# Work moved from VectorE to ScalarE, GpSimd and PSUM, and a new order of the matrix exponentials, in a fused Mamba and mixture-of-experts kernel

### What is the reference?

```python
h = layernorm(x) * (1 + ca) + sa                  # mod = silu(c) @ wmod gives sa, ca, ga, sb, cb, gb
# attn: Mamba. W_in, causal conv, silu; B, C, dt; the scan over 16 states; * silu(gate) @ W_out; layernorm
dA = exp(dt * A);  hs = hs * dA + (dt * x) * B;  y = sum_n(hs * C) + x * D
x = x + ga * attn(h)
h = layernorm(x) * (1 + cb) + sb
# ffn
xn = layernorm(h) * ln_g + ln_b
abel = gelu(xn @ aw1 + ab1) @ aw2 + ab2           # 1024 hidden
w = softmax(top_2(xn @ gate_w + gate_b))          # of 6 experts
moe = sum_e w_e * (gelu(xn @ ew1_e + eb1_e) @ ew2_e + eb2_e)      # 512 hidden each
nonabel = moe @ expm(G0) @ expm(G1) @ expm(G2) @ expm(G3)         # four 256x256 generators
gate = sigmoid(concat(abel, nonabel) @ gc_w + gc_b)
x = x + gb * (h + abel * (1 - gate) + nonabel * gate)
```

### What was edited?

- Exponentials: units of the schedule are sorted so that from the third round on each generator runs a round behind the one before it. The second round is a transpose of the square and no longer a product, the last transpose of each generator is gone, and fill ends in slot 16 (before: 17). The chain has one transpose, three products, and then a transpose with a product of one column; it runs in slots 17 to 21 (before: four products, 18 to 21).
- Polynomial: of the five VectorE operations that a generator had in round 3, one stays there. The other four (parts B and C) stand in slot -8 (B0, C0, B1) and in slots 0 to 2. Part L, before in the slots of the second round, stands in slots -8 and -3.
- Layernorm normalisations: from VectorE to ScalarE, with a shift made on GpSimd, except the front's first and the back's last.
- `xnl`, for all chunks but the last, and the rank products of the router: from VectorE to GpSimd. The first hidden product now waits for `xnh` alone, and for `xnl` where it is read.
- `h1l` on GpSimd stands before the slot's addition to y, and no longer after it.
- B and C: ScalarE writes the first bf16 part directly, and the lower parts are worked out in `misc`; the gate's tanh goes to `misc` instead of `th`.

```diff
-        ROUNDS = [("P", 1, 0, 2, "a"), ("P", 0, 1, 3, "a"), ("P", 3, 1, 3, "v"), ("T", 3, 3, 1, "a"), ("P", 1, 3, 0, "v")]
+        ROUNDS = [("P", 1, 0, 2, "a"), ("T", 2, 2, 3, "a"), ("P", 3, 1, 3, "v"), ("T", 3, 3, 1, "a"), ("P", 1, 3, 0, "v")]
         for _ in range(SQUARINGS):
             ROUNDS += [("T", 0, 0, 1, "a"), ("P", 1, 0, 0, "a")]
-        ROUNDS += [("T", 0, 0, 1, "a")]
         NR = len(ROUNDS)
+        UNITS = sorted([(rd, i) for rd in range(NR) for i in range(NROT)], key=lambda u: (u[0] + (u[1] if u[0] > 1 else 0), u[1]))
+        WITH_ONE = [xb[:, :, :], res[:, :, :], y[:, 1, :, :], dtx[:, 1, :, :]]
+        POLYS = {-8: ["L0", "L1", "L2", "B0", "C0", "B1"], -3: ["L3"], 0: ["C1", "B2"], 1: ["C2", "B3"], 2: ["C3"]}
+        def unit_done(rd, i):
+            return UNITS.index((rd, i)) + 1
...
-        UNITS = [(rd, i) for rd in range(NR) for i in range(NROT)]
-        FILL, CHAIN = {}, {NS + 2 + j: (j,) for j in range(NROT)}
+            return (s_ex_v if by == "v" else s_ex_a), sum(ROUNDS[r][4] == by for r, _ in UNITS[:unit_done(rd, i)])
...
+        FILL, CHAIN = {}, {NS + 1 + j: (j,) for j in range(NROT + 1)}
+        TURNED = [xm(0, 1), xm(1, 1)]
+        N_CHAIN = NROT + 2
         left = list(UNITS)
-        for slot, count in [(-11, 2), (-10, 2), (-3, 1), (-2, 1), (-1, 2)] \
-                + [(slot, 3 if slot % 3 else 2) for slot in range(NS + 2)]:
+        for slot, count in [(-11, 2), (-10, 1), (-6, 1), (-3, 2), (-2, 2), (-1, 1)] \
+                + [(slot, 3 if slot % 3 else 2) for slot in range(NS + 1)]:
             FILL[slot], left = FILL.get(slot, []) + left[:count], left[count:]
         assert not left
...
+            def shift(mv, rs, nm, ready, value, read, reads, done):
+                g.wait_ge(ready, value)
+                wait(g, read, reads)
+                for t in range(NT):
+                    G.tensor_scalar(nm[:, t:t + 1], mv[:, t, 0:1], rs[:, t:t + 1], -1.0, ALU.mult, ALU.mult).then_inc(done, 1)
...
+            def router_ranks(m):
+                g.wait_ge(s_rt, 4 * m + 2)
+                G.tensor_tensor(rk[:], rk[:], before[:].unsqueeze(1).to_broadcast([P, NT, NE, NE]), ALU.mult).then_inc(s_rk, 1)
+                G.tensor_tensor(rk2[:], rk2[:], after[:].unsqueeze(1).to_broadcast([P, NT, NE, NE]), ALU.mult).then_inc(s_rk, 1)
+                g.wait_ge(s_rk, 3 * m + 2)
+                G.tensor_tensor(rk[:], rk[:], rk2[:], ALU.add).then_inc(s_rk, 1)
...
+                    if n == 4 and b < NC - 1:
+                        shift(mv_b, rs_b, nm_b, s_b_rstd, 6 * b + 6, s_b_hat, NT * b, s_b_nm)
+                if n == 3 and f is not None and f > 0:
+                    g.wait_ge(s_h1, 2 * f + 2)
+                    wait(g, s_g_pe, f - 1)
+                    G.tensor_tensor(h1l[:, f % 2, :, :], th[:], h1h[:, f % 2, :, :], ALU.subtract).then_inc(s_h1l, 1)
+                if m is not None and m < NC - 1 and q == 0:
+                    g.wait_ge(s_xn, 4 * m + 4)
+                    wait(g, s_hid, PAIRS * m)
+                    G.tensor_tensor(xnl, xnT[:], xnh, ALU.subtract).then_inc(s_xnl, 1)
+                if m is not None and q == 2:
+                    router_ranks(m)
                 if sc is not None and slot < STEPS - 1:
                     i = NS * sc + n
...
                         g.wait_ge(s_y, i)
                     G.tensor_tensor(y[:, sc % 2, :, :], y[:, sc % 2, :, :], product(i), ALU.add).then_inc(s_y, 1)
-                if n == 3 and f is not None and f > 0:
-                    g.wait_ge(s_h1, 2 * f + 2)
...
+            def turn(bank, src):
+                for kr in range(KD):
+                    for kc in range(KD):
+                        last = TR(bank[:, kc * D + kr * P:kc * D + (kr + 1) * P], src[:, kr, kc * P:(kc + 1) * P], ident[:])
+                return last
             def chain_round(j):
+                bank = ep[j % 2]
                 if j == 0:
                     for i in range(NROT):
                         pe.wait_ge(*round_taken(NR - 1, i))
-                    pe.wait_ge(s_rot0, 3)
+                    turn(bank, xm(0, 0)).then_inc(s_v_pe, 1)
+                    return
+                pe.wait_ge(s_v_ev, j)
+                rows_t = TURNED[(j - 1) % 2]
+                if j < NROT:
+                    for mm in range(KD):
+                        for k in range(KD):
+                            last = M(bank[:, mm * D:(mm + 1) * D], xm(j, 0)[:, k, mm * P:(mm + 1) * P], rows_t[:, k, :],
+                                     start=(k == 0), stop=(k == KD - 1))
+                else:
+                    turn(bank, rows_t)
                     pe.wait_ge(s_ld_ffn, N_LD_FFN)
-                else:
-                    pe.wait_ge(s_v_ev, 2 * j)
-                for mm in range(KD):
-                    for k in range(KD):
-                        last = M(ep[mm][:, 0:D1], xm(NROT - 1 - j, 1)[:, k, mm * P:(mm + 1) * P], rot_tmp[j % 2][:, k, :],
-                                 start=(k == 0), stop=(k == KD - 1))
-                    last.then_inc(s_v_pe, 1)
+                    for mm in range(KD):
+                        for k in range(KD):
+                            last = M(ep[1][:, mm:mm + 1], rows_t[:, k, mm * P:(mm + 1) * P], rot[:, k, D:D1],
+                                     start=(k == 0), stop=(k == KD - 1))
+                last.then_inc(s_v_pe, 1)
             def spread(g):
...
-                    pe.wait_ge(s_xn, 4 * m + 4)
-                    pe.wait_ge(s_v_ev, 2 * NROT)
+                    pe.wait_ge(s_xn, 4 * m + 2)
+                    pe.wait_ge(s_v_ev, N_CHAIN)
...
+            def normalise_back(b):
+                act.wait_ge(s_b_nm, NT * b + NT)
+                wait(act, s_x_t, b)
+                for t in range(NT):
+                    A(xb[:, t, :], res[:, t, :], ACT.Identity, bias=nm_b[:, t:t + 1], scale=rs_b[:, t:t + 1]).then_inc(s_b_hat, 1)
...
                 for j in chain_at(slot):
-                    for mm in range(KD):
-                        act.wait_ge(s_v_pe, 2 * j + mm + 1)
-                        if j > 0:
-                            act.wait_ge(s_v_pe, 2 * j + 2)
-                        elif mm == 0:
-                            act.wait_ge(s_aw, 3)
-                        A(rot_tmp[(j + 1) % 2][:, mm, :], ep[mm][:, 0:D1], ACT.Copy).then_inc(s_v_ev, 1)
+                    act.wait_ge(s_v_pe, j + 1)
+                    done = ep[j % 2][:].rearrange("p (k c) -> p k c", k=KD)
+                    if j < NROT:
+                        A(TURNED[j % 2], done, ACT.Copy).then_inc(s_v_ev, 1)
+                    else:
+                        A(rot[:, :, 0:D], done, ACT.Copy).then_inc(s_v_ev, 1)
+                        A(rot[:, :, D:D1], ep[1][:, 0:KD].unsqueeze(2), ACT.Copy).then_inc(s_v_ev, 1)
...
                 if n == 12 and sc is not None:
                     act.wait_ge(s_gv, 2 * sc + 2)
-                    act.wait_ge(s_dt, min(sc + 2, NC))
-                    A(th[:], sg[:], ACT.Tanh).then_inc(s_gth, 1)
+                    A(two(misc), sg[:], ACT.Tanh).then_inc(s_gth, 1)
...
-            nq = [0]
-            def q_inc(inst):
-                inst.then_inc(s_ex_q, 1)
-                nq[0] += 1
+            def poly(name):
+                kind, i = name[0], int(name[1])
+                a_1, a_2, w_1 = xm(i, 0), xm(i, 2), WITH_ONE[i]
+                if kind == "L":
+                    v.wait_ge(*round_taken(0, i))
+                    V_.scalar_tensor_tensor(xm(i, 1), a_2, X2 / (X1 * SC), a_1, ALU.mult, ALU.add).then_inc(s_ex_q, 1)
+                if kind == "B":
+                    V_.scalar_tensor_tensor(w_1, a_2, Y2 / SC, a_1, ALU.mult, ALU.add).then_inc(s_ex_one, 1)
+                    v.wait_ge(s_ex_one, ones_done(name) - 1)
+                    V_.scalar_tensor_tensor(diagonal(w_1), ident_k, 1.0 / SC, diagonal(w_1), ALU.mult, ALU.add).then_inc(s_ex_one, 1)
+                if kind == "C":
+                    v.wait_ge(s_ex_one, ones_done("B" + name[1]))
+                    V_.scalar_tensor_tensor(a_1, a_2, (X6 - X7 * X3) / (X5 * SC), a_1, ALU.mult, ALU.add).then_inc(s_ex_one, 1)
+                    v.wait_ge(s_ex_one, ones_done(name) - 1)
+                    V_.scalar_tensor_tensor(diagonal(a_1), ident_k, X4 / (X5 * SC), diagonal(a_1), ALU.mult, ALU.add).then_inc(s_ex_one, 1)
             def setup(slot):
                 if slot == -15:
...
                     if rd == 3:
-                        q_inc(V_.scalar_tensor_tensor(xm(i, 3), xm(i, 3), X7 * X1 / X5, xm(i, 0), ALU.mult, ALU.add))
-                        v.wait_ge(s_ex_q, nq[0])
-                        q_inc(V_.scalar_tensor_tensor(xm(i, 3), xm(i, 2), (X6 - X7 * X3) / (X5 * SC), xm(i, 3),
-                                                      ALU.mult, ALU.add))
-                        v.wait_ge(s_ex_q, nq[0])
-                        q_inc(V_.scalar_tensor_tensor(xdiag(i, 3), ident_k, X4 / (X5 * SC), xdiag(i, 3), ALU.mult, ALU.add))
```

(85 more changed lines are left out.)

56 lines of the change are left out of this document (19 added, 37 removed).

### Where does the old version spend its time?

One profiled execution on the slowest core, in us unless ns is written; L12 is line 12 of the kernel. 1 busy time (PEld: TensorE's weight loads), 2 busy tenths in 40 slices (PEclk: granted clock), 3 DMA queues, 4 the chain that ended last, 5 costly groups with the idle time before them and its releaser, 6 DMA issues. The chain is left out here.

```text
span 448.9 us, 6506 instructions; the slowest of 8 cores (441.1 to 448.9 us)
## 1 busy us (share of the span) xinstructions
PE 391.4 (87%) x2185; PEld 322.2 (72%) x2185; DVE 311.9 (69%) x591; ACT 248.7 (55%) x562; POOL 178.9 (40%) x182
## 2 busy tenths in 40 slices
PE   3769937989996869999998999897899998999983
PEld 3558826777885558878886877686788886878871
DVE  2428899855897869579799979999999673121022
ACT  1458245969885773874478597472655502451400
POOL 2002244794894653335547346543336211030000
PEclk9999668677887777888889999999999999799995
DMA  6786403542330000000000000000000000000000
GB/s 151 210 202 77 141 1 54 180 118 70 94 96 0 0 1 1 1 1 1 1 1 1 2 1 25 0 1 1 2 0 25 2 0 1 0 4 21 1 0 24
DMA packets 21980, 16.99 MB, mean 38 GB/s; under 512 B 9646, under 2 KB 19004, under 8 KB 21948
## 3 DMA queue, kind: packets, MB, share of 16 engines
q1 hardware_dynamic: 21676, 16.58, 14.4%
q10 hardware_dynamic: 272, 0.00, 0.0%
HBM read 15.53 MB, written 1.05 MB: 37 GB/s over the span
## 5 line engine op out<-in xcount | busy, mean ns | idle before, releaser
L537 POOL TENSOR_TENSOR y<-y,ring 128x512 f32<-128x512 f32 x63 | 81.6, 1296 | 89.9 <-DVE ring L1301 89.4
L739 PE MATMUL hp<-xn,w1h 128*128 128x256 f16 x512 | 89.4, 289 | 8.8 <-issue 8.2
L974 ACT ACTIVATE hid<-hp,b 128x256 f32<-128x256 f32 x128 | 53.7, 470 | 74.8 <-PE hp L739 74.8
L759 PE MATMUL ep<-we,hid 128*128 128x256 f32 x384 | 89.9, 391 | 0.8 <-DVE na L1207 0.8
L759 PEld LDWEIGHTS ep<-we,hid 128*128 128x128 f32 x384 | 73.8, 196 | 11.6 <-DVE na L1207 1.3
L1295 DVE TENSOR_TENSOR_SCAN ring<-ring,state,u_bank 128x256 f32<-128x256 f32 x96 | 68.2, 735 | 4.6 <-issue 0.2
L739 PEld LDWEIGHTS hp<-xn,w1h 128*128 128x128 f16 x512 | 52.3, 104 | 19.9 <-issue 9.3
L874 ACT ACTIVATE ring<-dts,neg_a 128x256 f32<-128x256 f32 x128 | 54.9, 497 | 2.3 <-POOL dts L527 0.8
L1289 DVE TENSOR_TENSOR u_bank<-dtx,bc_bank 128x512 f32<-128x512 f32 x64 | 44.0, 688 | 14.0 <-PE bc_bank L615 13.9
L739 PE MATMUL hp<-xn,w1l 128*128 128x256 f16 x256 | 52.4, 289 | 0.0
L1301 DVE TENSOR_TENSOR ring<-ring,bc_bank 128x512 f32<-128x512 f32 x64 | 43.9, 686 | 2.2
(11 more groups left out here) (228 smaller groups left out, 607.6 us busy)
## 6 DMA issues: line engine op xcount, KB each, us to landing
stg<-in_L_ffn_ew_dram SPq DMA_DIRECT2D x6, 512.0 KB, 5.6
we<-in_L_ffn_ew_dram SPq DMA_DIRECT2D x6, 512.0 KB, 6.8
xr<-in_L_attn_x_dram SPq DMA_DIRECT2D x4, 256.0 KB, 10.4
we<-in_L_wmod_dram SPq DMA_DIRECT2D x1, 1024.0 KB, 12.2
stg<-in_L_ffn_aw_dram SPq DMA_DIRECT2D x2, 512.0 KB, 11.2
wa<-in_L_ffn_aw_dram SPq DMA_DIRECT2D x2, 512.0 KB, 9.9
out_dram<-nr SPq DMA_DIRECT2D x4, 256.0 KB, 2.1
ring<-in_L_wmod_dram SPq DMA_DIRECT2D x1, 512.0 KB, 6.1
```

The source lines that it names most:

```text
L537: G.tensor_tensor(y[:, sc % 2, :, :], y[:, sc % 2, :, :], product(i), ALU.add).then_inc(s_y, 1)
L739: last = M(o, wpart[:, k, ms], xpart[:, k, :], start=(i == 0), stop=(i == 5))
L759: last = M(bank, hidden_t[:, (j0 + kk // ME) % 4, kk % ME, t * P:(t + 1) * P], w[:, w0 + kk, :], start=(kk == 0), stop=(kk == nk - 1))
L974: last = A(hidden_t[:, j % 4, 2 * half + tile, :], src, ACT.Gelu, bias=b1[:, h:h + 1], scale=1.0 / WS)
```

### How fast was the old version?

| | |
|---|---|
| time, median of 3 runs | 449.28 us (447.47 to 449.76) |
| the profiled execution's own time | 450.72 us |
| its span on the slowest core, core 6 | 448.9 us |
| the other cores' spans | 441.1 to 446.7 us |
| TensorE busy | 391.4 us (87%) |
| VectorE busy | 311.9 us (69%) |
| ScalarE busy | 248.7 us (55%) |
| GpSimd busy | 178.9 us (40%) |
| mean granted TensorE clock, core 6 | 0.880 |

### What did the forecast say?

VectorE and TensorE were taken to limit alternately, both busy after the feed-forward starts, TensorE alone in the last 80 us. Savings 9 + 2 + 4 + 2.5 = 17.5 us, less 4.5 for the clock, gave 13 us: 436 us, range 428 to 445.

### Faster or slower?

Slower: a run takes 5.1% more time than it did.

| | before | changed |
|---|---|---|
| median | 448.88 us (447.47 to 449.76) | 471.76 us (469.28 to 474.36) |
| ratio, 95% interval | | 1.0511 (1.0457 to 1.0565) |
| spans of the cores, profiled execution | 441.1 to 448.9 us | 453.6 to 467.3 us |
| TensorE busy, slowest core | 391.4 us | 395.3 us |
| VectorE busy | 311.9 us | 294.7 us |

The change makes the kernel 5.1% slower. It does unload VectorE, by 17 us; TensorE is busier although it has 24 instructions fewer.

What follows compares the result with a forecast made beforehand.

Steps and rivals of the forecast that it cites:

- VectorE loses 9 us of work in slots 0 to 7, and that much time goes: Slots 0 to 7: polynomial parts, three left factors and one normalisation leave VectorE, saving some 9 us.
- The wait of 7.30 us for `h1l` goes: Slots 0 to 7: TensorE's 7.30 us wait for h1l goes with the new order, not added again.
- 2 us in the lead-in: Before slot 0: fewer products there save 2 us.
- 4 us from fewer products and more transposes in slots 8 to 21: Slots 8 to 21: four final transposes gone, four products become transposes, units placed earlier; 4 us saved, chain nothing.
- 1 us in each chunk from slot 22: Slots 22 to 63: some 3 us per chunk leave VectorE, which shares the limit; 1 us per chunk saved, 2 in all.
- the rival to which I gave 5%: GpSimd and ScalarE hand over xnl, xb, h1 late; TensorE stands 4 us more per chunk, about 453 us; slower 0.05.
- The clock takes 4.5 us, because denser work brings it down: Clock, 0.68 to 0.79 of full between 60 and 200 us, may fall sooner with denser TensorE work; 4.5 us taken off.

Runs made afterwards that it cites:

- round order with eight units ahead: Changed kernel with the exponentials' units sorted all four generators of a round, then the next, and eight units before slot 0 instead of nine: 446.15 us, ratio 0.9979.

### Why was the prediction wrong?

Forecast: 436 us, faster by 2.9%. Measured: 471.76 us, ratio 1.0511. The main cause of the measured outcome is how the units of the exponentials (the products or transposes of one round for one generator) stand against the slots: a unit reads a result that ScalarE or VectorE takes out of PSUM only at the end of its own program for the next slot, and the new order and the ninth unit ahead of slot 0 (before: eight) put such units where that copy is late. With the order alone undone the kernel was 2.3% slower than before instead of 5.1%, and with eight units ahead of slot 0 as well it was even (0.9979). The second cause is `xb` and `xnl`, which the feed-forward reads at its start, on ScalarE and GpSimd: with both also back on VectorE it took 435.2 to 440.5 us beside a median of 445.9 us for the kernel before, at least 1.2% less. How the exponentials' loss divides between the waits themselves and the lower clock that came with them is not settled: as the median of the cores, TensorE's idle time in slots 0 to 16 rose by 10.1 us and its busy time by 10.5. What each of the other parts of the change (the polynomial parts, the work in `misc`, the chain) is worth was not measured singly.

1. *VectorE loses 9 us of work in slots 0 to 7, and that much time goes.* This step failed. The work went (from 24.1 to 16.8 us busy between 60 and 85 us), the time did not: slot 8 began at 97.2 us, later than the 86.0 of the kernel before. I took the busy engine for the limit and summed what left it. TensorE's waits were not summed again for the new order; they rose from 13.1 to 24.2 us in slots 0 to 16 of core 6, and those for the exponentials' results among them from 3.6 to 21.8 us.
2. *The wait of 7.30 us for `h1l` goes.* In slot 3 of the slowest core it fell to 2.71 us, so it went in part. In slot 19 one of 3.79 us came up (before, on core 6: 0.66), at 162.46 us on TensorE.
3. *2 us in the lead-in.* Right: slot 0 started 2.5 us earlier.
4. *4 us from fewer products and more transposes in slots 8 to 21.* This step failed too: it priced the units and not their order. It also put a saving where there was none: the second round's four products stood wholly ahead of slot 0, and slots 0 to 15 hold 22 products and 20 transposes in the kernel before and in the changed one. Slot 16 began 16.4 us later. In round order with eight units ahead, slots 0 to 16 took 84.9 us on core 6, against 108.3 us in the changed kernel, with the same 42 units: TensorE idled 17.4 us instead of 24.2 and was busy for 67.5 us at a clock of 0.89 instead of 84.1 us at 0.72. These are traces of two chips, so some of the difference in clock can be the chip's; the times beside the kernel before (0.9979 and 1.0511) don't depend on that. Only slots 16 to 21, where the kernel before still ran the four last transposes, were faster, by some 4 us (30.6 to 26.4, median of the cores), as much as this step forecast.
5. *1 us in each chunk from slot 22.* Of two parts, one was right and under-sized: where the clock was the same in both kernels, the changed one gained 3.9 us in slots 40 to 54 (70.7 to 66.8 us, clock 1.00 and 0.98), TensorE idling 3.4 us less, and 3.3 and 4.3 us in slots 24 to 38 of cores 2 and 3 (clock 0.81 and 0.82); from slot 56 to 63 it gained nothing (28.6 and 28.9 us). The other part was the rival to which I gave 5%: ScalarE and GpSimd hand over `xb` and `xnl` late. It cost 5.6 us in slots 22 and 23, 5.1 from slot 39 to 40 and 2.6 from 55 to 56. That rival forecast 4 us a chunk, and it was the smaller of the two causes.
6. *The clock takes 4.5 us, because denser work brings it down.* This step failed in its reason, and its sign held only up to slot 22. There TensorE's work became sparser and the clock still fell: from 160 to 180 us the cores had 0.61 to 0.67 of full, against 0.71 to 0.81 before. Where products that nothing reads filled a wait, the product behind it ran at full clock (1.89 us against 3.17). In slots 0 to 16 of core 6 the fall shows as 6.4 us more busy time with as many units. In slots 24 to 38 the clock was higher than before on six cores (0.99 to 1.00 against 0.81 to 0.84), and with the same work their time there fell by 9.9 to 12.6 us, most of it by the clock. No run shows why it was higher there, nor the 4.5 us. The Trainium skill, "TensorE: Matmul & The Clock Gate", section "HAM oscillation — how this bites in real kernels", says of waits for DMA between groups of products that the clock falls to half in them and the next group starts cold. The traces agree, for waits on results that are taken out of PSUM: 3.17 us behind 4.78 us of idle time, against 1.89.

The granted clock also explains why the slowest core lost more than the others. The median of the cores' spans rose from 444.9 to 455.7 us, by 10.8, while the slowest core's rose by 18.4, from 448.9 to 467.3. That core, core 2, and core 3 had 0.81 of the full clock from 200 to 240 us, the other six 1.00, and in slots 24 to 38 these two took 71.9 and 70.9 us and the six 63.0 to 64.5. Why a core keeps the lower clock longer was not shown.

The Trainium skill, "PSUM — Partial Sum Buffer", section "Engine vs sequencer instructions", says that the queues of ScalarE, VectorE and GpSimd are strictly first in, first out. The trace agrees: ScalarE's copy for the exponentials' product of slot 5 stood behind its wait of 3.90 us for GpSimd's part of the convolution.

### What carries over to other kernels?

Where work is laid out in slots on engines that run in order, a unit's cost is not its duration but how long after it its result is taken, and by which engine, behind which waits. Before reordering or adding one unit, list for each slot which units read a result that is taken in that slot, who takes it and what stands ahead of it; one unit more or less ahead of the first slot was worth 2.5% of the time. Work that leaves a busy engine for a less busy one should go only where its reader is far off: `xb` cost more on ScalarE, which was 54% busy, than on VectorE, since its reader was the next instruction of TensorE; back on VectorE it gave 3.6 us. And compare stretches at the same clock, or with the clock beside them: 7 to 8 of the 11 us by which the changed kernel was faster in slots 24 to 38 came with a clock of 0.99 to 1.00 instead of 0.81 to 0.84.

### What did the runs show of the hardware that I had not expected?

- Short idle times cost twice: behind 4.78 us of idle time one unit's product (x8) took 3.17 us, 2.98 to 3.62 over the eight cores; with products that nothing reads put ahead of it, 1.89 us on all eight. With the order of the units alone undone, after waits of 0.66, 0.39, 2.17, 0.73 and 1.09 us between 228 and 239 us, pairs of products took 0.64 us instead of 0.38 for some 8 us (granted clock 0.50 from 240 to 245 us, which is the level of 1.2 GHz).
- A low clock also followed 32 products of one column each: with 0.76 us of idle time behind them, the next unit's product took 3.42 us, where the one ahead of them had taken 1.89.
- 32 products of the 128x128 identity with itself in f32 took 9.04 us (7.41 to 9.25 over the cores), x64 in the trace: each is two there.
